# A fused two-layer vision kernel: the second scan in turns of 64 tokens of each of two images, and its decay feed as one GpSimd operation of 768 columns

## What was changed

A turn now takes 64 tokens of each of the two images, side by side on the 128 partitions. The triangles become block-diagonal, the two states are one tile of 64 rows, and `pd` has 768 columns. GpSimd makes `r` in one operation, after its two others. Every per-turn load and store becomes two, one for each image, and dt is regrouped by four copies in DRAM at the beginning of the convolution stage.

```diff
 (mamba_conv, SyncE, ahead of its turns)
+            for i in range(IMAGES):
+                for part in range(IMAGES):
+                    sp.dma_start(dt_ch[i * CHUNK:(i + 1) * CHUNK].rearrange("p (q a) h -> p a q h", a=IMAGES)[:, part],
+                                 dt_raw[part * CHUNK:(part + 1) * CHUNK, i * NQ:(i + 1) * NQ, :]).then_inc(dt_moved, 16)
+            sp.wait_ge(dt_moved, 16 * IMAGES * IMAGES)
...
-TURNS = NQ * IMAGES
+TURNS = L * IMAGES // P
 LOW = 2 * NS
-ROWS2 = LOW + NS
+ROWS2 = 2 * LOW
+CHUNK = P // IMAGES
...
-        bz, y, state, yts = both("bz", [P, 2 * LOW + NS]), both("y", [P, DIN]), both("state", [ROWS2, D]), both("yts", [P, SLOTS, P])
-        r, gm, m = s.sb("r", [P, HEADS, P]), s.sb("gm", [P, P]), s.sb("m", [P, HEADS, P])
+        bz, y, yts = both("bz", [P, 3 * LOW]), both("y", [P, DIN]), both("yts", [P, SLOTS, P])
+        state = s.sb("state", [ROWS2, D])
+        r, gm, m = s.sb("r", [P, HEADS, CHUNK]), s.sb("gm", [P, P]), s.sb("m", [P, HEADS, P])
...
             def load_x(t):
...
-                sp.dma_start(xc[b][:, :, :], xbc[0:SLOTS].rearrange("s p t -> p s t")[:, :, at]).then_inc(xc_in[b], 16)
-                sp.dma_start(bt[b][:, :], bc_rows[0:NS, at]).then_inc(xc_in[b], 16)
+                for i in range(IMAGES):
+                    sp.dma_start(xc[b][:, :, rows[i]], xbc[0:SLOTS].rearrange("s p t -> p s t")[:, :, at(t, i)]).then_inc(xc_in[b], 16)
+                    sp.dma_start(bb[b][i * NS:i * NS + NS, rows[i]], xbc[SLOTS][0:NS, at(t, i)]).then_inc(xc_in[b], 16)
...
+            sp.wait_ge(set_up, SET_UP)
             load_x(0)
-            sp.wait_ge(set_up, SET_UP)
             load_c(0)
...
             def decay(t):
-                for j in range(3):
-                    ins = nc.tensor.matmul(pd[:, j, :], beyond[:, :], r[:, 4 * j:4 * j + 4, :], start=True, stop=True)
+                for j in range(2):
+                    ins = nc.tensor.matmul(pd[:, j, 0:D], beyond[:, :], r[:, HH * j:HH * j + HH, :], start=True, stop=True)
...
             def from_state(t):
-                if t >= IMAGES:
-                    pe.wait_ge(updated, t - 1)
+                if t >= 1:
+                    pe.wait_ge(updated, t)
...
-            def spread(t):                                        (ScalarE)
-                for h in range(HEADS):
-                    ins = nc.scalar.activation(r[:, h, :], upto[:, :], ACT.Copy, scale=da[:, tile, HEADS + h:HEADS + h + 1])
-                ins.then_inc(r_ready, 1)
...
-                nc.scalar.activation(pd[:, :, :], pd[:, :, :], ACT.Exp).then_inc(ex_ready, 1)
+                nc.scalar.activation(pd[:, 0:2, 0:D], pd[:, 0:2, 0:D], ACT.Exp).then_inc(ex_ready, 1)
...
             pool.wait_ge(row_in, 48)                              (GpSimd)
...
+            def spread(t):
+                if t >= 1:
+                    pool.wait_ge(d_ready, t)
+                else:
+                    pool.wait_ge(prepared, 2)
+                    pool.wait_ge(tri_in, 80)
+                nc.gpsimd.tensor_tensor(r[:, :, :],
+                                        da[:, t, HEADS:].rearrange("p (h a) -> p h a", a=1).to_broadcast([P, HEADS, CHUNK]),
+                                        upto_c[:, :].rearrange("p (a l) -> p a l", a=1).to_broadcast([P, HEADS, CHUNK]),
+                                        ALU.mult).then_inc(r_ready, 1)
+
+            spread(0)
             for t in range(TURNS):
+                decayed_x(t)
                 skip(t)
-                decayed_x(t)
+                if t + 1 < TURNS:
+                    spread(t + 1)
...
             def weights(t):                                       (VectorE)
-                nc.vector.tensor_tensor(m[:, :, :].rearrange("p (j h) l -> p j h l", j=3), pd[:, :, :].rearrange("p j (h l) -> p j h l", l=P),
-                                        gm[:, :].rearrange("p (a b l) -> p a b l", a=1, b=1).to_broadcast([P, 3, 4, P]),
-                                        ALU.mult).then_inc(m_ready, 1)
+                for i in range(IMAGES):
+                    ins = nc.vector.tensor_tensor(m[:, :, i * CHUNK:(i + 1) * CHUNK].rearrange("p (j h) l -> p j h l", j=2),
+                                                  pd[:, 0:2, 0:D].rearrange("p j (h l) -> p j h l", l=CHUNK),
+                                                  gm[:, i * CHUNK:(i + 1) * CHUNK].rearrange("p (a b l) -> p a b l", a=1, b=1).to_broadcast([P, 2, HH, CHUNK]),
+                                                  ALU.mult)
+                ins.then_inc(m_ready, 1)
```

More of the change, by code:

```diff
@@ L1741, with mamba_conv @@
 CT = -(-CONV // P)
-def mamba_conv(nc, c, w, xn, xbc):
+def mamba_conv(nc, c, w, xn, xbc, dt_raw, dt_ch):
     with Stage(nc, "v") as s:
@@ L1757, in mamba_conv @@
         w_in, stored = ([s.sem(f"{x}{b}") for b in range(IMAGES)] for x in ("w_in", "stored"))
-        loaded, zeroed, diag_set, projected, padded, pe_tapped, multiplied, pool_steps, summed, tapped, convolved, active = (s.sem(x) for x in (
-            "loaded zeroed diag_set projected padded pe_tapped multiplied pool_steps summed tapped convolved active".split()))
+        loaded, dt_moved, zeroed, diag_set, projected, padded, pe_tapped, multiplied, pool_steps, summed, tapped, convolved, active = (s.sem(x) for x in (
+            "loaded dt_moved zeroed diag_set projected padded pe_tapped multiplied pool_steps summed tapped convolved active".split()))
         block = s.block()
@@ L1902 @@
 HH = HEADS // 2
-TURNS = NQ * IMAGES
+TURNS = L * IMAGES // P
 LOW = 2 * NS
-ROWS2 = LOW + NS
+ROWS2 = 2 * LOW
+CHUNK = P // IMAGES
+NCH = L // CHUNK
 def mamba_scan(nc, c, w, x, sz, dt_raw, xbc, out):
     with Stage(nc, "s") as s:
-        ident, upto, beyond = s.sb("ident", [P, P]), s.sb("upto", [P, P]), s.sb("beyond", [P, P])
-        ones = s.sb("ones", [P, P])
+        ident, upto, beyond, total = (s.sb(x, [P, n]) for x, n in (("ident", P), ("upto", P), ("beyond", P), ("total", ROWS2)))
+        upto_c = s.sb("upto_c", [P, CHUNK])
         wo = s.sb("wo", [P, SLOTS, D])
@@ L1917, in mamba_scan @@
         raw, e, one_e, ln, corr = (s.sb(x, [P, NT, HEADS]) for x in ("raw", "e", "one_e", "ln", "corr"))
-        da, es, et = s.sb("da", [P, NT, 2 * HEADS]), s.sb("es", [P, 2, NT, HEADS]), s.sb("et", [2 * LOW, NT, HH])
+        da, es, et = s.sb("da", [P, NT, 2 * HEADS]), s.sb("es", [P, 2, NT, HEADS]), s.sb("et", [ROWS2, NT, HH])
         def both(name, shape):
             return [s.sb(f"{name}{b}", shape) for b in range(IMAGES)]
-        xc, bt = both("xc", [P, SLOTS, P]), both("bt", [NS, P])
+        xc, bb = both("xc", [P, SLOTS, P]), both("bb", [LOW, P])
         ca, cb = both("ca", [ROWS2, P]), both("cb", [ROWS2, P])
@@ L1943, in mamba_scan @@
         SET_UP = 2 + 4 * IMAGES
-        def tile_of(t):
-            return t % IMAGES * NQ + t // IMAGES
         def heads(t, rows=P, n=HEADS):
@@ L1960, in _, with at @@
         def _(sp):
-            xt, szg, xg, og = (a.rearrange("(b q p) d -> b q p d", b=IMAGES, p=P) for a in (x, sz, x, out))
-            bc_rows = xbc[SLOTS]
+            szg, xg, og = (a.rearrange("(b q p) d -> b q p d", b=IMAGES, p=CHUNK) for a in (sz, x, out))
+            rows = [slice(i * CHUNK, (i + 1) * CHUNK) for i in range(IMAGES)]
+            def at(t, i):
+                return slice(i * L + t * CHUNK, i * L + (t + 1) * CHUNK)
             def load_x(t):
-                q, b = divmod(t, IMAGES)
-                at = slice(b * L + q * P, b * L + (q + 1) * P)
-                sp.dma_start(xc[b][:, :, :], xbc[0:SLOTS].rearrange("s p t -> p s t")[:, :, at]).then_inc(xc_in[b], 16)
-                sp.dma_start(bt[b][:, :], bc_rows[0:NS, at]).then_inc(xc_in[b], 16)
+                b = t % IMAGES
+                for i in range(IMAGES):
+                    sp.dma_start(xc[b][:, :, rows[i]], xbc[0:SLOTS].rearrange("s p t -> p s t")[:, :, at(t, i)]).then_inc(xc_in[b], 16)
+                    sp.dma_start(bb[b][i * NS:i * NS + NS, rows[i]], xbc[SLOTS][0:NS, at(t, i)]).then_inc(xc_in[b], 16)
@@ L1970, in load_c @@
             def load_c(t):
[L1971 to L1974, removed]
+                b = t % IMAGES
+                for i in range(IMAGES):
+                    for tile, low in ((ca[b], 0), (cb[b], LOW)):
+                        sp.dma_start(tile[low + i * NS:low + i * NS + NS, rows[i]], xbc[SLOTS][NS:2 * NS, at(t, i)]).then_inc(ct_in[b], 16)
@@ L1976, in load_sz @@
             def load_sz(t):
-                q, b = divmod(t, IMAGES)
-                sp.dma_start(szt[b][:, :], szg[b, q]).then_inc(sz_in[b], 16)
+                b = t % IMAGES
+                for i in range(IMAGES):
+                    sp.dma_start(szt[b][rows[i], :], szg[i, t]).then_inc(sz_in[b], 16)
             def load_xin(t):
-                q, b = divmod(t, IMAGES)
-                sp.dma_start(xin[b][:, :], xg[b, q]).then_inc(xin_in[b], 16)
+                b = t % IMAGES
+                for i in range(IMAGES):
```

(80 more changed lines are left out.)

## The program it belongs to

```python
def ssd_minimal_discrete(X, A, Bm, Cm, block_len):
    A_cumsum = jnp.cumsum(A, axis=-1)
    L = jnp.exp(segsum(A))
    Y_diag = jnp.einsum('bclhn,bcshn,bhcls,bcshp->bclhp', Cm, Bm, L, X)
    decay_states = jnp.exp(A_cumsum[:, :, :, -1:] - A_cumsum)
    states = jnp.einsum('bclhn,bhcl,bclhp->bchpn', Bm, decay_states, X)
    ...
    new_states = jnp.einsum('bhzc,bchpn->bzhpn', decay_chunk, states)
    ...
    state_decay_out = jnp.exp(A_cumsum)
    Y_off = jnp.einsum('bclhn,bchpn,bhcl->bclhp', Cm, states, state_decay_out)
    Y = (Y_diag + Y_off).reshape(b, seqlen, h, p)
    return (Y, final_state)
```

## Where the time went without the edit

| | before |
|---|---|
| time, median of 3 (us) | 4498.96 (4497.12 to 4502.25) |
| the profiled execution: its own time, its span (us) | 4509.1, 4507.3 |
| busy over the span: PE, VectorE, ScalarE, GpSimd (us) | 3703.1, 3214.5, 1954.1, 1948.4 |
| granted TensorE clock, mean | 0.929 |
| first and last start of the GpSimd operation of L2216, once in each of the 36 turns (us) | 3768.0, 4276.1 |

### Profiler output for the unedited kernel

The page is one execution under the profiler, slowest core; times in us unless marked ns, Lnnn a source line. Parts: engine busy times, 40 slices in busy tenths (PEclk is TensorE's granted clock), DMA queues, the critical chain, the costliest instruction groups (busy, mean ns, idle before and its releaser), DMA issues. The chain is left out here.

```text
span 4507.3 us, 52612 instructions
## 1 busy us (share of the span) xinstructions
PE 3703.1 (82%) x17970; PEld 2184.9 (48%) x17970; DVE 3214.5 (71%) x3794; ACT 1954.1 (43%) x3187; POOL 1948.4 (43%) x1167
## 2 busy tenths in 40 slices
PE   4677876787678857768849999999968996999968
PEld 3333333333333423335537777777744554666622
DVE  6799969996999789976753333333353896888865
ACT  4544464445544554431223223223236674444435
POOL 4199927994499629972440000000045562222200
PEclk9799988998899979999869999999989997999989
DMA  4166725774367326775866666666656122222221
GB/s 145 47 217 220 204 99 178 221 220 141 124 227 219 105 65 210 220 218 192 288 256 249 239 234 236 238 234 235 239 176 234 63 78 100 85 85 84 79 78 63
DMA packets 319487, 771.49 MB, mean 171 GB/s; under 512 B 39970, under 2 KB 170134, under 8 KB 315606
## 3 DMA queue, kind: packets, MB, share of 16 engines
q1 hardware_dynamic: 298246, 689.15, 46.9%
q0 software_dynamic: 16128, 66.07, 4.1%
q10 hardware_dynamic: 4944, 14.22, 0.8%
HBM read 615.75 MB, written 153.58 MB: 171 GB/s over the span
## 5 line engine op out<-in xcount | busy, mean ns | idle before, releaser
L825 POOL TENSOR_TENSOR c_cb<-c_h,c_cb 128x768 f32<-128x768 f32 x576 | 1028.1, 1810 | 35.7 <-DVE c_h L798 30.5
L719 PE MATMUL c_py<-c_cb,ss2d_ident 128*128 128x512 f32 (+1 forms) x2304 | 875.1, 514 | 5.9 <-POOL c_cb L825 5.7
L719 PEld LDWEIGHTS c_py<-c_cb,ss2d_ident 128*128 128x128 f32 x2304 | 424.1, 198 | 394.2 <-issue 338.0
L798 DVE TENSOR_TENSOR_SCAN c_h<-c_a,c_carry,c_pb 128x768 f32<-128x768 f32 x288 | 510.1, 1799 | 0.0
L1673 POOL DMA_INDIRECT g_ye<-yd,l_yat x72 | 76.9, 1068 | 995.6 <-DVE g_eps L1588 975.3
L1387 PE MATMUL m_ph<-m_xt,m_wt 128*128 128x256 f16 x4212 | 481.8, 274 | 6.5 <-DMA m_wt<-wsp 5.7
L740 ACT ACTIVATE c_a<-ss2d_dt,ss2d_aneg 128x768 f32<-128x768 f32 x432 | 402.5, 933 | 192.8 <-DVE c_h L798 170.3
L1435 ACT ACTIVATE m_act_out<-m_ph,m_b 128x256 f32<-128x256 f32 x468 | 196.0, 470 | 657.5 <-PE m_ph L1387 657.5
L705 PE MATMUL c_pb<-ss2d_bc,ss2d_sel 96*64 96x512 bf16 (+3 forms) x1152 | 234.1, 354 | 287.4 <-DVE c_h L798 240.5
L1401 PE MATMUL m_py<-m_wt,m_hh 128*128 128x384 f16 x1872 | 462.7, 326 | 0.0
L1387 PEld LDWEIGHTS m_ph<-m_xt,m_wt 128*128 128x128 f16 x4212 | 410.3, 98 | 58.5 <-issue 6.0
(11 more groups left out here) (324 smaller groups left out, 6911.5 us busy)
## 6 DMA issues: line engine op xcount, KB each, us to landing
m_wt<-wsp SPq DMA_DIRECT2D x78, 2304.0 KB, 8.6
c_cb<-cd SPq DMA_DIRECT2D x384, 384.0 KB, 4.1
c_cb<-cd SPq DMA_DIRECT2D x384, 192.0 KB, 3.9
c_bb<-cd SPq DMA_DIRECT2D x96, 384.0 KB, 5.0
xs<-a_zero SPq DMA_DIRECT2D x75, 384.0 KB, 4.6
c_bb<-cd SPq DMA_DIRECT2D x96, 192.0 KB, 4.2
o_wc<-in_wm POOLq DMA_DIRECT2D x24, 768.0 KB, 10.4
wsp<-o_ws POOLq DMA_DIRECT2D x24, 768.0 KB, 7.9
```

Of the source, the lines that this page charges most:

```text
L719: ins = nc.tensor.matmul(py[:, top:end], ident[:, :], cb[m % CBUFS][:, top:end], start=False, stop=n == NS - 1)
L798: nc.vector.tensor_tensor_scan(h[m % HBUFS][:, :], rate(m), source, carry[:, n:n + 1] if seg else 0.0, ALU.mult, ALU.add).then_inc(scanned, 1)
L825: nc.gpsimd.tensor_tensor(cb[m % CBUFS][:, :], h[m % HBUFS][:, :], cb[m % CBUFS][:, :], ALU.mult).then_inc(weighed, 1)
```

## Measured

The kernel now needs 0.79% less time.

| | before | after |
|---|---|---|
| time, median (us) | 4498.04 (4 runs, 4496.72 to 4502.25) | 4465.85 (4 runs, 4463.70 to 4468.34) |
| ratio to before | | 0.9921, 95% interval 0.9908 to 0.9933 |
| the profiled execution: its own time, its span (us) | 4509.1, 4507.3 | 4464.98, 4462.2 |
| the scan, from the load of `raw` to the last `xo` (us) | 3754.5 to 4306.4: 551.9 | 3747.6 to 4260.8: 513.2 |
| first to last `xo`, 35 turns (us) | 494.5, 14.13 each | 457.6, 13.07 each |

The change made the kernel 32.2 us faster by the medians. In the two traces the scan alone is 38.7 us shorter. The traced execution before was a long one (4509.1 us beside a median of 4498.04), and part of its distance lies ahead of the scan, which began 6.9 us later than in the trace after; that part is no effect of the scan's new turn.

A forecast was written before the change was run, and what follows sets the result against it. The prediction took TensorE to bound the scan, busy for all 450 us of the stretch at 14.26 us a turn. It summed 4499 - 46 (narrower decay product) + 3 (start) = 4456 us, range 4441 to 4480.

The forecast's parts named there:

- the main term: TensorE's decay product in the scan: four passes of 384 columns replace six of 512, saving 36 x 1.28 = 46 us.
- About 1.28 us goes per turn: TensorE's decay product in each scan turn falls from 2.58 to 1.3 us, leaving VectorE 12.98 us to keep up with.
- VectorE near 12 us, and TensorE still sets the turn: In each scan turn VectorE's work, after reliefs and additions, stays near 12 us, within the 12.98 us, so TensorE remains the bound.
- up to 1 us: In each scan turn GpSimd's `r`, estimated at 1.5 to 1.8 us, may delay the gate's start by this much.
- GpSimd waits for `xdt` first, which gives back 1.1 us: VectorE's `xdt` in each scan turn, 2.09 us where an equal shape takes 0.94, no longer has GpSimd's `xd` beside it.
- The start: At the scan's start, `r` waits for the row constants behind more transfers; 3 us were allowed.
- The dt copies should hide behind the convolution: The copies regrouping dt, in the convolution stage, should be hidden; no time was added to the sum for them.
- The way to slower: GpSimd's three operations, 4.8 us, hold VectorE up in full: 15.9 us a scan turn, kernel 4558 us; chance of slower 0.06.

## Review

### Why the direction and the main term were right, and 10 us were missing

The forecast was 4456 us: 46 us less for TensorE's narrower decay product (36 turns of 1.28 us), and 3 us more at the start of the scan. The kernel took 4465.85 us.

The main cause of the measured gain is that the decay product of a turn is half as wide. TensorE was busy for all of the 450 us of the scan looked at before the change, and its passes over the decays fell from 2.58 to 1.29 us of each turn. With the product issued twice, and everything else of the change kept, the kernel took 4508.0 us against 4465.9, and the turn went back to 14.28 us.

- "About 1.28 us goes per turn": right, 1.29 us in the trace. With `r` made by ScalarE again, and all else of the change kept, the turn was 12.99 us, against the 12.98 us that were forecast.
- "VectorE near 12 us, and TensorE still sets the turn": this step failed. VectorE's busy time was about right (397.49 / 420 x 13.15 = 12.4 us), but the turn came to 13.15 us. I had seen that GpSimd's `r` could delay the gate, said "up to 1 us", and then compared only the sum of VectorE's work with the turn. In the turn shown after the change the hold-up is 0.18 + 1.09 = 1.27 us on two operations of the gate (1.19 and 2.11 us for 1.01 and 1.02), and it sits between the end of the output product and the moment when TensorE may overwrite the turned `x`. That chain had less room: in the kernel before, the weighing that TensorE must wait for ended at 4015.90 and the transposes began at 4017.12, 1.22 us later, of which 0.15 us pass even where TensorE does wait (4018.69 to 4018.84 after the change). So 1.27 - 1.07 = 0.20 us should come through; the turns of the two kernels (13.15 us, and 12.99 with `r` on ScalarE) differ by 0.16. With `r` on ScalarE instead, the gate's operations fell to 1.01 and 1.02 us, the scan was 5.8 us shorter than with `r` on GpSimd, and the kernel took 4457.3 us. A second case bears the chain out: in the kernel before, with `r` as one GpSimd operation of 1536 columns, a hold-up of 1.61 us less the same room leaves 0.54 us, and the turn grew by 0.51 us, from 14.26 to 14.77.
- "GpSimd waits for `xdt` first, which gives back 1.1 us" of VectorE's time: the size was right (2.09 to 0.95 us). By itself it is worth nothing: with only GpSimd's order changed in the kernel before, the ratio was 0.9999.
- The start: 3 us were allowed because `r` waits behind the row constants, and the first decay product came 3.4 us later. The size was near, the reason mostly another: with `r` on ScalarE, where it waits for no row constants, the product still came 2.5 us later than in the kernel before, so that wait was worth 0.9 us. The first transposes already began 2.1 us later: in both traces they wait for the loads of x, B and C, which are doubled now and stand behind two more constants. How these two share the 2.1 us, no run separates. By the first `xo` the whole was made good again (57.4 us from the load of `raw` before, 55.6 after).
- The dt copies should hide behind the convolution: right. From the first load of the convolution's weights to the scan's load of `raw` it is 268.5 us before (3486.0 to 3754.5) and 268.4 after (3479.2 to 3747.6).
- The way to slower, GpSimd holding VectorE up in full with all three operations: not so. Only the 1.27 us above were lost; `m`, which reads PSUM, ran beside `xde` and `xd` at its 0.95 us a piece.

The sum in the traces: the 35 distances from `xo` to `xo` give 494.5 - 457.6 = 36.9 us, what comes before the first `xo` 1.8 us, together 38.7 us. With `r` on ScalarE the same sum is 551.9 - 507.4 = 44.5 us, near the forecast's 43. So `r` on GpSimd took 5.8 us of the 10 us that were missing, 5.0 of them between the first and the last `xo`, where the hold-up is, and 0.8 ahead of them.

The two medians say 32.2 us, the ratio of 0.9921 says 35.5, and its interval about 30 to 41. Against the median of 22 further runs of the kernel before, 4502.84 us, the same 4465.85 us are 37.0 us less, so the few runs of the kernel before may be much of what stands between 32 and 39. That isn't settled: those 22 runs spanned 15 us, and the scan's beginning moved between 3747.5 and 3754.5 us among six traces without any order. The same goes for the kernel with the product twice, whose scan was 1.7 us shorter than before while its median was 5 us longer.

### What to carry to other kernels

Where one engine is back to back, price a change by that engine's passes; a relief of another engine may come to nothing, as the reordering of GpSimd's work did here. But before a saving is counted in full, walk the chain by which the other engines answer within the turn, and take its room off: work moved to an idle engine can lengthen that chain by holding up a third. Place a GpSimd operation that reads SBUF where VectorE works on PSUM, or keep it on ScalarE if that has the time.

### What the runs showed of the hardware

- A GpSimd operation and a VectorE operation with two SBUF operands took turns, rather than sharing. In the kernel before with `r` as one GpSimd operation, `r` of 1536 columns took 2.75 us, and the VectorE operation of 768 columns that began during it ended 0.81 us after it, 2.62 us long instead of 1.01. VectorE's operations with a PSUM operand kept their length (0.95 us). The Trainium skill says in "SBUF — State Buffer", section "Who interferes with whom", that a VectorE instruction with two SBUF inputs contends with a GpSimd instruction that reads SBUF, and it calls such contention an exclusive lock. These traces agree with it.
- What began first decided who waited. In the changed kernel four operations of a turn follow one another so: GpSimd's `xd` ended at 4013.87; the gate's first operation, begun at 4013.49, ended 0.81 us after that and took 1.19 us instead of 1.01; GpSimd's `r`, begun at 4013.84 during the gate's first operation, took 2.19 us instead of the 1.47 it takes with nothing beside it; the gate's second operation, begun during `r`, ended 0.80 us after it and took 2.11 us instead of 1.02. The same section of the Trainium skill names the order of issue, not the operations' shape, as what decides who blocks, and this turn agrees: VectorE's two operations have one shape, and they lost 0.18 and 1.09 us where GpSimd's operation had 0.38 and 1.31 us left when they began. With `r` of 1536 columns it had 1.81 us left, and VectorE lost 1.61. Each time the loss is about 0.2 us less than what was left.
- ScalarE's spreading hardly gets shorter with narrower columns: 12 operations of 128 columns took 3.60 us, 12 of 64 columns 2.97 us. GpSimd's one operation took 2.75 us for 1536 columns and 1.47 us for 768.
